# Edge tiles padded to 128, summed one by one, in a two-layer graph kernel

### What does this kernel compute?

```python
h = jnp.maximum(_layernorm(x), 0.0)                      # layer 0: relational convolution, 4 edge types
h_all = jnp.einsum('nd,rdf->nrf', h, rel_W) + rel_b
agg = segment_sum(h_all[src, edge_type], dst) / jnp.maximum(deg, 1.0)[:, None]
x1 = layer_norm(h + h @ self_W + self_b + agg, ln1_w, ln1_b)
x = x + layer_norm(x1 + gelu(x1 @ W1 + b1) @ W2 + b2, ln2_w, ln2_b)

h = jnp.maximum(_layernorm(x), 0.0)                      # layer 1: attention (GAT) along and against the edges
def gat_conv(x, src, dst, W, att_src, att_dst, bias):    # 4 heads of 64 channels
    h = jnp.einsum('nd,dhc->nhc', x, W)
    a_s, a_d = jnp.sum(h * att_src, -1), jnp.sum(h * att_dst, -1)
    e = leaky_relu(a_s[src] + a_d[dst], 0.2)
    ex = jnp.exp(e - segment_max(e, dst)[dst])
    alpha = ex / (segment_sum(ex, dst)[dst] + 1e-16)
    return segment_sum(alpha[:, :, None] * h[src], dst).reshape(N, 256) + bias
fused = jnp.concatenate([gat_conv(src->dst), gat_conv(dst->src)], 1) @ W_fuse + b_fuse
return x + relu(batch_norm(fused) * bn_gamma + bn_beta)
```

### What was edited?

Blocks are padded to a multiple of 128 edges. So `NTILE` goes from 926 to 878, `NTILE_UP` from 928 to 880 and the batches of stage E from 232 to 220. Each tile has a block of its own (`tile_block`), and its sum is added to `acc` by itself: in B two adds a pair out of three PSUM slots, in E eight adds a batch out of four banks. Block numbers are read into registers several at a time (`load_blocks`). In E the three bf16 parts become one set of 24 weight columns; ScalarE copies the product to `turned` as bf16, and a second product with `sel` adds the three rows of each head into `p_e`, which has one bank where it had two. VectorE scales two of the eight tiles, where it scaled four, and ScalarE six. In B the own product is issued in four pieces, one every second pair. In A the last relation weights and the bias share a semaphore; in C `n3` and `n3T` lie in the rings of `xin` and `y`.

```diff
-SG = 2
-SE = SG * P
-
-NG = (E + NB * (SE - 1)) // SE
-NTILE = NG * SG
+SE = P
+
+NTILE = (E + NB * (SE - 1)) // SE
...
+def load_blocks(nc, engine, ap, max_val):
+
+
+    return nc.values_load_multi_w_load_instructions(ap, engines=[engine], min_val=0, max_val=max_val)[1]
...
-                for i in range(2):
-                    link(V.tensor_scalar(pad_on[:, :, i], missing[:], row_at[:, i:i + 1], None, ALU.is_gt))
-                link(V.copy_predicated(runs[:, d, 0, EC:EC + 2 * NB].bitcast(I32), pad_on[:].rearrange("p b i -> p (b i)").bitcast(I32),
-                                       pad_key[:].rearrange("p b i -> p (b i)")))
+                link(V.tensor_scalar(pad_on[:], missing[:], row_at[:, 0:1], None, ALU.is_gt))
+                link(V.copy_predicated(runs[:, d, 0, EC:EC + NB].bitcast(I32), pad_on[:].bitcast(I32), pad_key[:]))
...
-                    pool.wait_ge(s_sum, k - (RING - 1))
+                    pool.wait_ge(s_sum, (k - RING) * PR + PR)
                     pool.nop(nofuse=True)
-                for j in range(SG):
+                for j in range(PR):
...
             def step(k, u, r):
                 if isinstance(k, int):
                     strips(k)
-                if live(k, NG):
+                if live(k, NPR):
                     if reused(k, RP):
-                        dve.wait_ge(s_sum, k - 1)
-                    for j in range(SG):
-                        V.tensor_scalar(hot[:, u % RP, j], iota_row[:], local[:, bass.ds(k * SG + j, 1)], None,
+                        dve.wait_ge(s_sum, (k - 1) * PR)
+                    for j in range(PR):
+                        V.tensor_scalar(hot[:, u % RP, j], iota_row[:], local[:, bass.ds(k * PR + j, 1)], None,
                                         ALU.is_equal).then_inc(s_hot, 1)
-                if live(k - 1, NG):
-                    b = dve.value_load(group_block[0:1, 0, bass.ds(k - 1, 1)], min_val=0, max_val=NB - 1)
+                if live(k - 1, NPR):
+                    q = k - 1
+                    at = q * PR % BT
+                    blocks = load_blocks(nc, mybir.EngineType.DVE, tile_block[0:1, q * PR // BT, 0, at:at + PR], NB - 1)
                     if k == 1:
                         V.tensor_copy(half(0), p_zero[:, 0].unsqueeze(1).broadcast_to([P, HALF // 512, 512])).then_inc(s_add, 1)
                         dve.wait_ge(s_set, CLEAR)
-                    dve.wait_ge(s_sum, k)
-                    dve.wait_ge(s_add, k)
-                    at = acc[:, bass.ds(b * W1, W1)]
-                    V.tensor_tensor(at, at, p_sum[:, (u + 1) % RP, D - HD:D - HD + W1], ALU.add).then_inc(s_add, 1)
-
-            all_steps(NG, RING, 1, step)
+                    for j, b in enumerate(blocks):
+                        dve.wait_ge(s_sum, q * PR + j + 1)
+                        dve.wait_ge(s_add, 1 + q * PR + j)
+                        at = acc[:, bass.ds(b * W1, W1)]
+                        V.tensor_tensor(at, at, p_sum[:, (q * PR + j) % SLOTS_B, D - HD:D - HD + W1], ALU.add).then_inc(s_add, 1)
...
-                pe.wait_ge(s_hot, k * SG + SG)
-                if reused(k, RP):
-                    pe.wait_ge(s_add, k)
-                pe.wait_ge(s_rows[u], r * (16 * SG) + 16 * SG)
-                for j in range(SG):
-                    T.matmul(p_sum[:, v, D - HD:D], hot[:, v, j], rows[u][j][:, 0:HD], start=(j == 0), stop=(j == SG - 1))
-                    m = T.matmul(p_sum[:, v, D:D - HD + W1], hot[:, v, j], rows[u][j][:, HD:W1], start=(j == 0), stop=(j == SG - 1))
-                m.then_inc(s_sum, 1)
-                n = (k - OWN_AT) // OWN_EVERY
-                if 0 <= n < NB and (k - OWN_AT) % OWN_EVERY == 0:
-                    pe.wait_ge(s_own, KD)
-                    pe.wait_ge(s_turned[n % 2], n // 2 * 16 + 16)
-                    pe.wait_ge(s_set, CLEAR)
-                    if n >= 2:
-                        pe.wait_ge(s_self_out, n - 1)
-                    for c in range(KD):
-                        m = T.matmul(p_zero[:, n % 2], hT[:, n % 2, c * P:(c + 1) * P], own_w[:, c], start=(c == 0), stop=(c == KD - 1))
-                    m.then_inc(s_self, 1)
-
-            all_steps(NG, RING, 0, step)
+                pe.wait_ge(s_hot, k * PR + PR)
+                pe.wait_ge(s_rows[u], r * (16 * PR) + 16 * PR)
+                for j in range(PR):
+                    t = k * PR + j
+                    if t >= SLOTS_B:
+                        pe.wait_ge(s_add, 1 + (t - SLOTS_B) + 1)
+                    T.matmul(p_sum[:, t % SLOTS_B, D - HD:D], hot[:, v, j], rows[u][j][:, 0:HD], start=True, stop=True)
+                    T.matmul(p_sum[:, t % SLOTS_B, D:D - HD + W1], hot[:, v, j], rows[u][j][:, HD:W1], start=True, stop=True).then_inc(s_sum, 1)
+                n, c = (k - OWN_AT) // OWN_EVERY, (k - OWN_AT) % OWN_EVERY
+                if 0 <= n < NB and c % 2 == 0:
+                    c //= 2
+                    if c == 0:
+                        pe.wait_ge(s_own, KD)
+                        pe.wait_ge(s_turned[n % 2], n // 2 * 16 + 16)
+                        pe.wait_ge(s_set, CLEAR)
+                        if n >= 2:
+                            pe.wait_ge(s_self_out, n - 1)
+                    m = T.matmul(p_zero[:, n % 2], hT[:, n % 2, c * P:(c + 1) * P], own_w[:, c], start=(c == 0), stop=(c == KD - 1))
+                    if c == KD - 1:
+                        m.then_inc(s_self, 1)
...
-        n3 = sb(ctx, "n3C", [P, D])
-        n3T = sb(ctx, "n3TC", [P, D])
...
-    GB = TB // SG
+    BANKS = 4
     H2 = 2 * H
-    GE = SG * P
-    ORDER = [0, 2, 1, 3]
-    ADDS = [H, H, 1, 1]
+    ORDER = [0, 4, 1, 5, 2, 6, 3, 7]
+    ADDS = [H, H, 1, 1, 1, 1, 1, 1]
     EACH = sum(ADDS)
+    OWN = 2
+    SCALED = [4, 5, 2, 6, 3, 7]
+    TURN_AT, KEEP_AT = 3, 5
+    PH = PARTS * H2
...
+        sel = sb(ctx, "selE", [PH, H2], BF16)
+        turned = sb(ctx, "turnedE", [PH, BE], BF16)
+        p_e = ps(ctx, "p_eE", [P, 512])
+        p_part = ps(ctx, "p_partE", [P, 512])
...
-                for n, i in enumerate(ORDER):
+                for n in range(0, TB, 2):
                     if reused(k, RING):
-                        pool.wait_ge(s_sum, (k - RING) * GB + (n + 1))
+                        pool.wait_ge(s_sum, (k - RING) * TB + (n + 2))
                         pool.nop(nofuse=True)
-                    for t in range(i * SG, i * SG + SG):
+                    for t in ORDER[n:n + 2]:
...
-                    S.mul(scaled[:], p_e[0:H2, v], SLOPE).then_inc(s_scaled, 1)
+                    S.mul(scaled[:], p_e[0:H2, 0:BE], SLOPE).then_inc(s_scaled, 1)
...
-                    for j in range(BT):
-                        for h in range(H):
-                            at = rows[w][:, BT + j, h * HW:(h + 1) * HW]
-                            S.activation(at, at, ACT.Copy, scale=weight[:, v, j, H + h:H + h + 1]).then_inc(s_msg_act, 1)
-                if live(k - AHEAD, NBATCH):
-                    q, v = k - AHEAD, (u - AHEAD) % R2
-                    act.wait_ge(s_drop, q + 1)
-                    if reused(q, R2):
-                        act.wait_ge(s_change, q - 1)
-                    S.activation(kept[:, v:v + 1], drop[:, v:v + 1], ACT.Exp).then_inc(s_kept, 1)
+                for n in range(len(SCALED) + 1):
+                    if n == TURN_AT and live(k - AHEAD + 1, NBATCH):
+                        q = k - AHEAD + 1
+                        act.wait_ge(s_expand, q + 1)
+                        if reused(q, 1):
+                            act.wait_ge(s_e, q)
+                        S.copy(turned[:], p_part[0:PH, 0:BE]).then_inc(s_turned, 1)
+                    if n == KEEP_AT and live(k - AHEAD, NBATCH):
+                        q, v = k - AHEAD, (u - AHEAD) % R2
+                        act.wait_ge(s_drop, q + 1)
+                        if reused(q, R2):
+                            act.wait_ge(s_change, q - 1)
+                        S.activation(kept[:, v:v + 1], drop[:, v:v + 1], ACT.Exp).then_inc(s_kept, 1)
+                    if n < len(SCALED) and live(k - AHEAD - 1, NBATCH):
+                        t, v, w = SCALED[n], (u - AHEAD - 1) % R2, (u - AHEAD - 1) % RING
+                        for c in range(t // BT * H, t // BT * H + H):
+                            at = rows[w][:, t, c % H * HW:(c % H + 1) * HW]
+                            S.activation(at, at, ACT.Copy, scale=weight[:, v, t % BT, c:c + 1]).then_inc(s_msg_act, 1)
...
+            link(V.tensor_tensor(sel[:], ident[0:PH, 0:H2], ident[0:PH, H2:2 * H2], ALU.add))
+            link(V.tensor_tensor(sel[:], sel[:], ident[0:PH, 2 * H2:3 * H2], ALU.add))
...
-            def block_of(f, n):
-                d, j = ORDER[n] // 2, ORDER[n] % 2
-                return dve.value_load(group_block[0:1, d, bass.ds(f * 2 + j, 1)], min_val=0, max_val=2 * NB - 1)
-
-            def gather_sums(f, v, blocks):
-                n0 = PIECES
-                for n, i in enumerate(ORDER):
-                    d, b = i // 2, blocks[n]
```

(142 more changed lines are left out.)

61 lines of the change are left out of this document (29 added, 32 removed).

### Where does the old version spend its time?

How to read it: one execution, slowest core, us unless ns; L and a number is a source line. 1 busy time by engine, 2 the same in 40 slices (tenths; PEclk the granted TensorE clock), 3 DMA queues, 4 the chain that set the end, 5 groups by cost and what they waited for, 6 DMA issues and landing times. The chain is left out here.

```text
span 5586.6 us, 91661 instructions
## 1 busy us (share of the span) xinstructions
PE 4841.2 (87%) x23609; PEld 3402.7 (61%) x23609; DVE 3987.6 (71%) x9003; ACT 1994.6 (36%) x7016; POOL 2672.7 (48%) x2794
## 2 busy tenths in 40 slices
PE   9999967888888879999996888888788788888797
PEld 4444445666666657777775666666566566666554
DVE  4888875444444446555558988999899998999943
ACT  8211110000000024444443544555445554545534
POOL 0000037777777710000006777777777777777600
PEclk9999989999999999999997998998999999999999
DMA  3322257777777751111115555555555555555713
GB/s 141 121 102 103 100 177 224 228 225 230 228 228 226 216 104 60 55 61 53 61 44 128 137 137 137 137 139 138 137 137 139 137 136 138 138 138 138 124 46 147
DMA packets 328656, 767.47 MB, mean 137 GB/s; under 512 B 64588, under 2 KB 138076, under 8 KB 321820
## 3 DMA queue, kind: packets, MB, share of 16 engines
q0 software_dynamic: 163168, 497.60, 33.7%
q1 hardware_dynamic: 130348, 174.25, 11.0%
q10 hardware_dynamic: 34704, 90.53, 4.2%
HBM read 643.30 MB, written 118.83 MB: 136 GB/s over the span
## 5 line engine op out<-in xcount | busy, mean ns | idle before, releaser
L1157 POOL DMA_INDIRECT rowsE<-gat_rows,stageE x1856 | 1782.5, 960 | 1511.1 <-ACT stageE L1195 945.3
L698 POOL DMA_INDIRECT rowsB<-rel_rows,stageB x926 | 888.3, 959 | 1109.8 <-ACT stageB L681 780.8
L1375 PE MATMUL p_sE<-rowsE,hotE 128*128 128x260 f32 x3712 | 994.3, 427 | 0.0
L1223 ACT ACTIVATE rowsE<-rowsE,weightE 128x65 f32<-128x65 f32 x3712 | 915.1, 335 | 5.8 <-issue 0.9
L1375 PEld LDWEIGHTS p_sE<-rowsE,hotE 128*128 128x128 f32 x3712 | 769.9, 213 | 135.0
L826 PE MATMUL p_sumB<-rowsB,hotB 128*128 128x256 f32 x1852 | 576.5, 393 | 212.5 <-DMA rowsB<-rel_rows,stageB 154.8
L1395 PE MATMUL p_eE<-ident,rowsE 128*8 128x128 f32 x3712 | 492.2, 291 | 263.4 <-DMA rowsE<-gat_rows,stageE 263.3
L809 DVE TENSOR_TENSOR acc<-acc,p_sumB 128x513 f32 x463 | 319.3, 690 | 518.2 <-PE p_sumB L827 512.2
L561 PE MATMUL p_oA<-acc,hTA 128*128 128x512 f32 x1568 | 685.4, 593 | 0.1
L1395 PEld LDWEIGHTS p_eE<-ident,rowsE 128*8 128x8 f32 x3712 | 341.5, 95 | 392.7 <-DMA rowsE<-gat_rows,stageE 303.1
L826 PEld LDWEIGHTS p_sumB<-rowsB,hotB 128*128 128x128 f32 x1852 | 331.7, 191 | 370.2 <-issue 212.0
(11 more groups left out here) (201 smaller groups left out, 6228.9 us busy)
## 6 DMA issues: line engine op xcount, KB each, us to landing
placeE<-local_rows SPq DMA_DIRECT2D x464, 128.0 KB
rel_rows<-acc ACTq DMA_DIRECT2D x49, 1024.0 KB, 3.9
rowsE<-gat_rows,stageE POOLq DMA_INDIRECT x1856
rowsB<-rel_rows,stageB POOLq DMA_INDIRECT x926, 3.8
gat_rows<-tableC ACTq DMA_DIRECT2D x98, 134.0 KB, 2.0
xinA<-in_x SPq DMA_DIRECT2D x49, 256.0 KB, 2.6
turned_rows<-hTA SPq DMA_DIRECT2D x49, 256.0 KB, 4.0
in_order<-turned_rows SPq DMA_DIRECT2D x49, 256.0 KB, 4.6
```

What stands on the lines that cost most here:

```text
L698: nc.gpsimd.indirect_dma_start(out=rows[u][j][:, 0:D], out_offset=None, in_=g["rel_rows"], in_offset=bass.IndirectOffsetOnAxis(ap=stage[:, ...
L1157: nc.gpsimd.indirect_dma_start(out=rows[u5][:, t], out_offset=None, in_=g["gat_rows"], in_offset=bass.IndirectOffsetOnAxis(ap=stage[:, u5, ...
L1223: S.activation(at, at, ACT.Copy, scale=weight[:, v, j, H + h:H + h + 1]).then_inc(s_msg_act, 1)
L1375: m = T.matmul(p_s[:, i, 0:TW], hot[:, v, i * SG + j], rows[w][:, i * SG + j, 0:TW], start=(j == 0), stop=(j == SG - 1))
```

### What were the times without the change?

| what | value |
|---|---|
| median of 3 timed runs | 5587.86 us (5579.81 to 5593.09) |
| profiled execution, its own time | 5588.39 us |
| its span in the trace | 5586.6 us, granted clock 0.953 |
| PE / DVE / ACT / POOL busy | 4841.2 / 3987.6 / 1994.6 / 2672.7 us |
| DMA moved | 767.47 MB, mean 137 GB/s |

### What happened to the run time?

Run time went up by 6.0%.

The changed kernel takes 5921.15 us (5919.28 to 5926.36) against 5586.07 us beside it: a ratio of 1.0601, 95% interval 1.0584 to 1.0617. It is 335 us slower, where 127 us less was forecast.

A forecast was written before the change was run, and what follows sets the result against it. GpSimd's gathers bound the attention stage, with VectorE passing it after the change: -47 us there, -75 in the first edge stage, some 5 more from sorting and padding, sum -127, so 5461 us; range 5375 to 5565.

The forecast's parts named there:

- VectorE's rows: Attention stage: VectorE gains four adds a batch (1.63 us), loses half the scaling (0.61 us), about 10.2 us, passing GpSimd.
- The allowance: Attention stage: 0.25 us a batch for the single score bank chaining row products behind the previous subtract, making 10.45 us.
- its strongest rival: Attention stage: VectorE keeps its 0.87 us wait, register loads show between adds; 11.3 us a batch, kernel near 5650; slower 0.10.
- GpSimd as the limit, batches as the unit: Attention stage: GpSimd's gathers fill a batch of 10.11 us, so twelve batches fewer are 121 us.
- the first edge stage: First edge stage: 439 pairs at 2.58 us, 1133 against 1208 us, -75; the second add fits VectorE's idle time.
- the own product in four pieces: First edge stage: issuing the own product in four pieces should shorten stalls slightly, within 2.58 us a pair against 2.61.

### Why was the prediction wrong?

**The main cause.** In the attention stage the change reads the eight block numbers of a batch (four tiles in each direction) into VectorE's registers at once, right ahead of the max of the leaky ReLU, when VectorE has little left to run. In the trace this takes 2.8 us: one load of 0.60 us, then about 0.28 us of register operations and a range check for each number. VectorE stands about 2.15 us of it in every one of 220 batches, and VectorE, with 10.0 us of work in 12.3, is the engine that limits the stage. With this reading alone spread in pairs behind four long instructions, the kernel went from 5921.15 to 5651.76 us, the batch from 12.3 to 11.0 us, and the gap ahead of the max from 2.25 to 0.42 us. The kernel before reads four numbers a batch, about 0.6 us each, behind the issue of two instructions of 1.2 us, where no row shows them. The Trainium skill's page "Runtime: NRT & Kernel Launch" (Instruction fetch mechanics; its Terms say from HBM) states about 200 ns for each register that is loaded; an estimate by that is 1.6 us for eight. Here the numbers lie in SBUF and the load of all eight took 0.60 us, so the measured load is the lower; most of the 2.8 us is not the load.

**The step that failed.** The prediction added up VectorE's rows: four more adds (1.63 us), half the scaling less (0.61 us), so 10.2 us a batch, and it allowed 0.25 us for row products that wait for the previous subtract, 10.45 us in all. The rows were right: VectorE's work measured 10.0 us. What failed is that this sum put the reading of the block numbers at nothing, without a reason. It measured 2.25 us a batch ahead of the max. The attention stage was forecast 47 us shorter and came out 367 us longer; moving the reading gave back 273 of those 414. The rows of busy time leave register instructions out, and whether these cost little, behind a long instruction, or nearly their full length, where the engine has run out of work, is a matter of place in the program, which the diff showed. The allowance was too small as well: with the reading spread, VectorE still stands 0.9 us of an 11.0 us batch. The prediction named loads "showing between" the adds in its strongest rival, at 11.3 us a batch and 5650 us, and gave slower a chance of 0.10; it lacked the length of the reading, and the measured batch was 12.3.

**GpSimd as the limit, batches as the unit: right.** That fewer tiles at the same rate give 121 us in the attention stage and more than 60 in the first edge stage was borne out by a kernel with the padding alone. Its sums are still made over two tiles and added to the block of the first, so they are wrong where a pair holds two blocks; it took 5389.4 us, 200 less than the kernel before beside it, 119 of that in the attention stage and 75 in the first edge stage. That 75 is also the forecast for the first edge stage is luck: 63 of it were the 24 pairs less, the rest was for the own product in four pieces, which that kernel does not have.

**What the rest costs.** With the reading spread the kernel is still 262 us above the padding alone. 213 of that is in the attention stage, where VectorE's work is 10.1 us a batch (2016.59 of 2200 us, at 11.0 us) against 9.2 with the padding alone: the adds tile by tile bring VectorE's work level with GpSimd's 10.1, so that VectorE's gaps now lengthen the batch. These are mostly two, 0.42 us ahead of the max, where the scores come late, and 0.33 us ahead of the factor (the small instruction behind the scaling), where the last pair of numbers is still being read. This is read from the traces; how the 213 us divide between the adds, the reading that still shows and the new products and copies was not tried.

**The first edge stage: mis-sized.** The forecast was 75 us less; measured were 32 less, though padding alone gives 75. Between 1000 and 1900 us it gathers nearly as fast as before (688 gathers, 693 before). The loss is at its start: 138 gathers up to 1000 us where there were 167, and 29 times 1.3 us is 38 us. There VectorE, busy 225 of 300 us where it was 194, also does the index work of the next stage, and has twice the adds. And the reading shows here too: a pair's two numbers are read right ahead of its adds, in 1.1 us, and VectorE's idle time ahead of the adds that ends with nothing drawn ("issue") goes from 5.7 to 33.6 us (700 to 1000 us; before, then after):

```profile
L809 DVE TENSOR_TENSOR acc<-acc,p_sumB 128x513 f32 x81 | 55.8, 689 | 87.0 <-PE p_sumB L827 81.0 <-issue 5.7 <-DVE acc L804 0.2
...
L816 DVE TENSOR_TENSOR acc<-acc,p_sumB 128x513 f32 x131 | 90.3, 690 | 58.6 <-issue 33.6 <-PE p_sumB L835 12.5 <-DVE acc L816 11.9
```

How the loss divides between these was not tested: spreading the attention stage's reading left this stage's as it was. No gain from the own product in four pieces is to be seen, and it was not tried alone.

**TensorE's half clock: an effect.** It looked like the cause: the sums after the gap ran at 1.2 GHz. With filler products in that gap the granted clock of the stage rose from 0.84 to 0.97 and the kernel gained 19 us of 335. Those sums had waited for VectorE's adds or for ScalarE's scaling (3200 to 5000 us):

```profile
L1383 PE MATMUL p_sE<-rowsE,hotE 128*128 128x260 f32 x2344 | 794.7, 492 | 347.4 <-DVE acc L1294 188.3 <-ACT rowsE L1248 153.6
```

With VectorE's reading spread, the clock rose to 0.93 by itself.

### What carries over to other kernels?

Instructions that a profile leaves out of busy time can still hold an engine up: look for the register instructions of the engine that limits (here under the line of the helper that issues them), and put them behind the issue of a long instruction, a few at a time, not where the engine has run out of work. A gap that ends with a late input may hide another of the same length: move the input, and see whether the gap goes with it. Before a bundle of edits, cost the one that shortens the work by itself; here the padding was worth 3.6%, and the edits around it, some of which it needs to give the right sums, took back more than that.

### What did the runs show of the hardware?

- Reading block numbers from SBUF into VectorE's registers took one load of 0.30 us for one number (the kernel before), 0.53 us for two (the reading spread) and 0.60 us for eight (the changed kernel), in 3200 to 5000 us:

```profile
L1266 DVEq TENSOR_LOAD <-group_block x712: 297/305/339, 3200.5 to 4994.3; - x178
...
L91 DVEq TENSOR_LOAD <-tile_block x654: 524/534/556, 3202.5 to 4999.8; - x164
...
L91 DVEq TENSOR_LOAD <-tile_block x146: 593/596/612, 3211.3 to 4994.5; - x146
```

- The register operations (0.18 to 0.19 us) and the range check (0.02 us) of each number came on top, about 0.28 us from one number to the next. Whether a reading without the check would be shorter was not tried.
- Eight numbers in one go stalled VectorE for 2.15 to 2.25 us a batch, in three kernels with different orders and clocks. Four readings of two, 1.1 us each and so longer in all, stood behind instructions of 0.68 to 1.28 us, and of them only the 0.33 us ahead of the factor shows, as "issue":

```profile
L1372 DVE TENSOR_SCALAR factorE<-p_mixE 128x8 f32<-128x8 f32 x163 | 27.2, 167 | 54.7 <-issue 54.7
```

- A stretch at granted clock 0.50 made 3.7 us out of 2.0 us of sums, once a batch. Raising the stage's clock from 0.84 to 0.97 with filler was worth 19 us in all, the fillers' own time included; the 2.8 us of reading on VectorE still stood in every batch.
